# Maxima steps issued in pairs on the matmul engine of a two-layer graph network kernel

**Trace summary.** The page is one execution under the profiler, slowest core; times in us unless marked ns, Lnnn a source line. Parts: engine busy times, 40 slices in busy tenths (PEclk is TensorE's granted clock), DMA queues, the critical chain, the costliest instruction groups (busy, mean ns, idle before and its releaser), DMA issues.

```text
span 1248.1 us, 29014 instructions
## 1 busy us (share of the span) xinstructions
PE 1183.5 (95%) x11804; PEld 696.5 (56%) x11804; DVE 1083.1 (87%) x1813; ACT 823.0 (66%) x1271; POOL 545.5 (44%) x289
## 2 busy tenths in 40 slices
PE   2779999999999999999999999999999999999996
PEld 1425555665555556565565656556565655656555
DVE  6678899898998989899898989989898998989874
ACT  4247667585766758576675866768586675858653
POOL 2122544635354363545435344454535445453521
PEclk9779999999999999999999999999999999999999
DMA  4141222314122241422214142221513233140220
GB/s 168 32 100 35 72 70 77 99 36 121 54 69 73 65 111 36 113 63 70 73 48 128 36 101 68 76 73 36 136 39 87 64 88 80 36 119 19 62 60 18
DMA packets 85989, 90.73 MB, mean 73 GB/s; under 512 B 8674, under 2 KB 77410, under 8 KB 85858
## 3 DMA queue, kind: packets, MB, share of 16 engines
q1 hardware_dynamic: 85858, 88.88, 26.3%
HBM read 29.96 MB, written 8.40 MB: 31 GB/s over the span
## 4 chain that ended last, share of the span: by engine, by line
PE 75%; DVE 11%; ACT 9%; issue 3%; POOL 0%; DMA 0%; SPq 0%; DVEq 0%; ACTq 0%
PE f_ps L414 33%; PE o_ps L414 10%; PE s_ps L530 7%; PE s_ps L532 7%; DVE maxima L1137 6%; PE s_ps L508 4%; ACT p_f L840 4%; PE o_ps L550 4%; PE o_ps L554 4%; PE o_ps L552 4%; ACT h_f L771 2%; ACT p_s L847 2%; PE m_ps L564 2%; DVE vl L1125 2%; ACT hT L779 1%
## 5 line engine op out<-in xcount | busy, mean ns | idle before, releaser
L1455 POOL TENSOR_TENSOR p_s<-p_f,p_s 128x1024 f16<-128x1024 f32 x111 | 256.4, 2310 | 472.2 <-ACT p_s L847 268.1
L1137 DVE TENSOR_REDUCE maxima<-s_ps 128x2 f32<-128x1024 f32 x256 | 306.0, 1216 | 36.2 <-PE s_ps L508 36.2
L840 ACT ACTIVATE p_f<-s_ps 128x1024 f32<-128x1024 f32 x256 | 259.7, 1022 | 96.1 <-PE s_ps L532 72.7
L530 PE MATMUL s_ps<-qa,ka 128*128 128x512 f16 x512 | 195.4, 382 | 15.4 <-ACT p_f L840 11.5
L550 PE MATMUL o_ps<-vh,p_s 128*128 128x65 f16 x2048 | 202.5, 194 | 2.2 <-POOL p_s L1455 1.7
L554 PE MATMUL o_ps<-vh,p_s 128*128 128x65 f16 x2048 | 202.6, 194 | 0.0
L552 PE MATMUL o_ps<-vl,p_s 128*128 128x64 f16 x2048 | 202.3, 192 | 0.0
L550 PEld LDWEIGHTS o_ps<-vh,p_s 128*128 128x128 f16 x2048 | 186.5, 98 | 23.6 <-DVE o_pair L1161 8.1
L532 PE MATMUL s_ps<-qb,km 66*128 66x512 f16 x512 | 194.9, 381 | 0.0
L1147 DVE TENSOR_TENSOR p_s<-p_f,p_s 128x1024 f16<-128x1024 f32 x145 | 179.8, 1241 | 16.1 <-ACT p_s L847 16.0
L552 PEld LDWEIGHTS o_ps<-vl,p_s 128*128 128x128 f16 x2048 | 185.7, 98 | 13.4
(11 more groups left out here) (105 smaller groups left out, 1934.0 us busy)
## 6 DMA issues: line engine op xcount, KB each, us to landing
adj_sb<-in_adj SPq DMA_DIRECT2D x16, 1024.0 KB, 5.2
qa<-slab SPq DMA_DIRECT2D x128, 128.0 KB
ka<-slab SPq DMA_DIRECT2D x128, 128.0 KB
xin<-in_x SPq DMA_DIRECT2D x16, 512.0 KB, 4.0
qb<-slab SPq DMA_DIRECT2D x64, 128.0 KB
km<-slab SPq DMA_DIRECT2D x64, 128.0 KB
out<-x SPq DMA_DIRECT2D x16, 512.0 KB, 2.8
mask_all<-mask_bias_rows SPq DMA_DIRECT2D x16, 128.0 KB, 3.2
```

The source lines that it names most:

```text
L530: nc.tensor.matmul(s_ps[:, half, k, :], ka[:, h, cols], qa[:, h, :], start=True, stop=False)
L840: nc.scalar.activation(p_f[:, half, :].rearrange("p (k n) -> p k n", k=2), s_ps[:, half], ACT.Exp, scale=DH ** -0.5).then_inc(s_free[half], 1)
L1137: nc.vector.reduce_max(maxima[:, h:h + 2, it], s_ps[:, j % 2], AX_X).then_inc(s_free[j % 2], 1)
L1455: nc.gpsimd.tensor_tensor(p_s[:, h % 2, half, LO, :], p_f[:, half, :], p_s[:, h % 2, half, HI, :], ALU.subtract).then_inc(p_lo[half], 1)
```

**Timings so far.**

- median of three runs: 1246.88 us
- the profiled execution, its own time: 1249.92 us
- its span: 1248.1 us
- TensorE matmul busy: 1183.5 us, 95%
- VectorE busy: 1083.1 us, 87%
- ScalarE busy: 823.0 us, 66%
- GpSimd busy: 545.5 us, 44%
- mean granted TensorE clock: 0.986
- reductions of maxima, VectorE: 256 of 1216 ns, 306.0 us
- matmuls of maxima steps, TensorE: 512 of 389 ns, 92.7 us busy

**Reference program.**

```python
h = jnp.maximum(_layernorm(x), 0.0)
t = jnp.einsum('bnm,bmf->bnf', adj, h)
x = x + relu(t @ kernel)                       # graph layer
h = jnp.maximum(_layernorm(x), 0.0)
q, k, v = split(h @ W_qkv)                     # 8 heads of 64
dots = jnp.einsum('bhid,bhjd->bhij', q, k) * 64 ** -0.5
attn = softmax(where(mask, dots, -big)) * 0.33
attn = attn + 0.33 * adj + 0.33 * exp(-adj)
x = x + (attn @ v) @ W_out + b_out
```

**Modification.**

`maxima_steps(f, p, g, k)` issues steps 2k and 2k + 1 one behind the other and takes the place of two calls of `maxima_step`. Each step still waits for its own half to be free and still raises its own semaphore. The wait for the high parts of the keys comes once per pair. The orders of the other engines are as before, and so is the order in which each half is used.

```diff
-            def maxima_step(f, p, g, j):
-
-                t, it = 2 * g + j // NT, j % NT
-                if it < 2:
+            def maxima_steps(f, p, g, k):
+
+                t = 2 * g + k // 2
+                if k % 2 == 0:
                     pe.wait_ge(f_hi, hi_count(f, F_PAIR[t] + K))
-                wait(pe, s_free[j % 2], s_max(f, g, j))
-                for odd in range(2):
-                    rows = slice(DH * odd, DH * odd + DH)
-                    last = nc.tensor.matmul(s_ps[:, j % 2, odd, :], slab[rows, Q, HI, t, it * P:(it + 1) * P],
-                                            slab[rows, K, HI, t, :], start=True, stop=True)
-                last.then_inc(s_full[j % 2], 1)
+                for j in (2 * k, 2 * k + 1):
+                    it = j % NT
+                    wait(pe, s_free[j % 2], s_max(f, g, j))
+                    for odd in range(2):
+                        rows = slice(DH * odd, DH * odd + DH)
+                        last = nc.tensor.matmul(s_ps[:, j % 2, odd, :], slab[rows, Q, HI, t, it * P:(it + 1) * P],
+                                                slab[rows, K, HI, t, :], start=True, stop=True)
+                    last.then_inc(s_full[j % 2], 1)
...
                 scores(b, p, 0, 1)
                 if before:
                     projection(b - 1, 0)
-                maxima_step(b, p, 1, 0)
                 if before:
                     projection(b - 1, 1)
-                maxima_step(b, p, 1, 1)
+                maxima_steps(b, p, 1, 0)
                 scores(b, p, 1, 0)
                 if before:
                     projection(b - 1, 2)
-                maxima_step(b, p, 1, 2)
                 if before:
                     projection(b - 1, 3)
-                maxima_step(b, p, 1, 3)
-                maxima_step(b, p, 1, 4)
+                maxima_steps(b, p, 1, 1)
                 u_product(b, 0)
-                maxima_step(b, p, 1, 5)
+                maxima_steps(b, p, 1, 2)
                 u_product(b, 1)
-                maxima_step(b, p, 1, 6)
                 scores(b, p, 1, 1)
                 attend(b, p, 0, 0)
                 attend(b, p, 0, 1)
-                maxima_step(b, p, 1, 7)
+                maxima_steps(b, p, 1, 3)
                 scores(b, p, 2, 0)
...
                     values(f, 0)
-                    maxima_step(f, q, 0, 0)
                 scores(b, p, 7, 1)
                 attend(b, p, 5, 0)
                 attend(b, p, 5, 1)
                 if front:
-                    maxima_step(f, q, 0, 1)
-                    maxima_step(f, q, 0, 2)
+                    maxima_steps(f, q, 0, 0)
                     values(f, 1)
-                    maxima_step(f, q, 0, 3)
+                    maxima_steps(f, q, 0, 1)
                 pair_transposes(b, 2)
                 if front:
                     values(f, 2)
-                    maxima_step(f, q, 0, 4)
                     values(f, 3)
-                    maxima_step(f, q, 0, 5)
-                    maxima_step(f, q, 0, 6)
+                    maxima_steps(f, q, 0, 2)
                     queries_keys(f, 2, Q)
                 attend(b, p, 6, 0)
                 if front:
-                    maxima_step(f, q, 0, 7)
+                    maxima_steps(f, q, 0, 3)
                     queries_keys(f, 2, K)
```

More of the change, by code:

```diff
@@ L631, in first @@
                 values(0, 2)
-                maxima_step(0, 0, 0, 0)
-                maxima_step(0, 0, 0, 1)
+                maxima_steps(0, 0, 0, 0)
                 values(0, 3)
-                for j in range(2, 6):
-                    maxima_step(0, 0, 0, j)
+                maxima_steps(0, 0, 0, 1)
+                maxima_steps(0, 0, 0, 2)
                 queries_keys(0, 2, Q)
                 queries_keys(0, 2, K)
-                maxima_step(0, 0, 0, 6)
                 queries_keys(0, 3, Q)
-                maxima_step(0, 0, 0, 7)
+                maxima_steps(0, 0, 0, 3)
                 maxima_transpose(0, 0)
```

**Outcome.** Run time went up by 6.3%.

The kernel now takes 1327.07 us (median of four runs, 1326.02 to 1328.79) against 1247.24 us beside it: a ratio of 1.0634, 95% interval 1.0619 to 1.0648, or 79.8 us slower. The profiled execution spans 1324.7 us at a mean granted clock of 0.988, against 1248.1 us at 0.986, so the clock has no part in the loss.

A forecast was written before the change was run, and what follows sets the result against it. TensorE, busy 95% of the span with an in-order queue, was taken as the bound. Waits of 5.5 us per batch less about 2 us gave 3.5 us, 55 us over some 15.5 batches: 1302 us, range 1262 to 1332.

The forecast's parts named there:

- Direction: Whole kernel: chances given were slower 0.87, within 0.3% 0.04, faster 0.09.
- Waits in the second group of heads: Second group's maxima steps: later reductions delay scores, the third projection and step 5; together about 3.2 us per batch.
- step 5: Maxima step in the second group of heads, forecast to wait some 0.4 us for reduction 3.
- Waits in the first group: First group: VectorE idles 1.2 us; step 3 and later steps wait for reductions and low parts, about 2.3 us.
- Joins and slack: Per batch, about 2 us taken off 5.5 us, for joins not already used up in waits and slack elsewhere.
- The price of a join: On TensorE, five fewer joins per batch at 0.2 to 0.4 us each give back 1 to 2 us.
- The other side: Waits hide in both queues' slack, joins give 0.4 us each: 32 us faster, 1215 us; chance of faster 0.09.
- an equal cost for every pair: Experiments' rival: issuing two steps in a row itself costs 0.62 us for each of some 128 pairs, anywhere; no chance given.

**Why the prediction was right in kind and too small in size.**

**The main cause.** The pairs made the reductions of maxima start late, and TensorE then waited out reductions, and the VectorE work queued behind them, that had run under its other work before. With reductions cut from 1.22 to 0.42 us, once with single steps and once with pairs, and nothing else changed, pairing cost 18.2 us (1256.34 against 1238.19) instead of 79.8 us (1327.07 against 1247.24), and TensorE's waits for reductions and low parts of values fell from 80.9 to 24.8 us. That the place of a pair decides is shown by the kernel with all pairs kept and only the first pair of the second group of heads moved ahead of a projection tile: 1303.87 us, 23.2 us of the loss recovered.

**Direction: right.** Slower was forecast with a chance of 0.87, and the kernel became 6.3% slower (interval 6.2 to 6.5%). The time lies 5 us inside the upper end of the range, 1332 us: the range held by little.

**Waits in the second group of heads: right in kind, somewhat too large.** Some 3.2 us per batch were forecast, from scores that wait for reduction 0, a projection tile that waits for an addition behind it, a maxima step (5) that waits for reduction 3, and scores that wait for reduction 6. In the stretch of these steps TensorE's idle time went from none to 2.69 us: 1.11 us ahead of the scores of head 1, 0.39 us ahead of the projection tile and 1.11 us ahead of the scores of head 2 are nearly all of it. The 0.4 us of step 5 do not appear as idle time of the matmuls.

**Waits in the first group: right in kind, somewhat too small.** About 2.3 us were forecast; TensorE's idle time in that stretch went from 0.05 to 2.77 us. VectorE's new gap of 1.23 us is there as forecast, and step 3 waits 1.06 us. The largest wait of TensorE there, 1.71 us for a low part of the values, was covered only in general, as later steps that wait for reductions and low parts. That the two waits together came out so near, 5.41 us of new idle time against 5.5 us, is in part luck: one was 0.5 us too large and the other 0.4 us too small.

**Joins and slack: the step that failed.** From the sum of 5.5 us per batch the prediction took 2 us, for joins of steps that save TensorE time and for slack elsewhere. What came back was 0.33 us of TensorE's busy time in one batch (72.57 to 72.24), and 7.2 us in the whole span, 0.46 us per batch. In the stretches where the steps stand, TensorE had 0.05 us of idle time in 41.2 us before, so there was nothing to absorb a wait. With the term at its measured size, 5.41 - 0.33 = 5.08 us per batch, and 15.5 batches give 79 us where 79.8 us were measured; with 2 us taken off it was 55 us, and so 1302 us instead of 1327 us.

**The price of a join: at the low end, and nothing in the time.** 0.2 to 0.4 us each was forecast, from 0.21 us of idle time on entry and 0.23 us on exit of a single step, seen on the weight loads. In the kernel before with one more join, the weight loads of the scores behind it started 0.30 us earlier but their matmuls only 0.19 us, and the step moved ahead of a projection tile delayed the addition that the next tile waits for: the kernel took 1251.06 us, 0.23% more than before. Five joins at 0.19 us would be an estimated 1 us per batch, more than the 0.33 us that busy time fell by. Matmuls start 0.22 us apart and last 0.38 us, and one with a wait behind it is counted to its end, so a wait can hide part of such a gain; how much is not shown. The Trainium skill, TensorEngine Tiling (Array Packing), section Key Properties, says that a change of tiling mode drains TensorE. The trace agrees where 64-row matmuls follow projection tiles of 128 rows: 0.21 us of idle time charged to issue, and none between the steps of a pair whose halves are both free. Behind attention products no such idle time is recorded on entry.

**The other side.** The strongest way to a faster kernel was that the waits hide in slack and the joins give 2 us per batch. It failed on the same fact: TensorE had 0.05 us of slack in the 41.2 us where the steps stand, and the joins gave less than 0.5 us.

What stays open is how the loss divides among single pairs. Only the first pair of the second group was moved by itself (1.45 us of the 3.16 us by which its stretch had grown); the rest is read from waits in the trace. Open too is why one more join with no late reduction made the kernel 3.2 us slower: the trace accounts for part of it.

**What to carry to other kernels.**

When two engines feed each other through a double buffer in order, an early small piece of work for the second engine can be worth more than the join that it costs the first, as here: look at what the second engine does between the two issues, for it will run later and its whole length can land on the first. Sum such waits as they stand. Slack may be taken off only if the rows of that very stretch show idle time; an engine that is busy 20.99 of 20.99 us has none. Kernels with only one half of the change each lost 40.6 and 39.1 us here, just what an equal cost for every pair would give, and yet one pair moved elsewhere gave 23.2 us back: where halves happen to fit such a rival, move one piece without changing its form before believing it.

**What the runs showed of the hardware.**

A reduction of 1024 fp32 values per partition out of the score buffer, which lies in PSUM, took 1.22 us and one of 256 values 0.42 us, so 768 values fewer save 0.80 us, or 1.04 ns per value. The Trainium skill, VectorE: DVE Perf Modes, in its cycle table under the section on the TRN2 errata, gives 120 cycles plus, without a speed-up, one per value at 0.96 GHz for a PSUM source: an estimate of 1.19 us and 0.39 us by that page, just under both measured lengths.

Less load on VectorE alone was worth little with single steps: its busy time fell from 87% to 72% of the span, and the kernel went from 1247.83 to 1238.19 us, by 0.8%. An engine at 87% next to one at 95% was not the limit as a whole, and yet the place of its reductions was worth 6%.
